# Query and key parts in a decoder kernel: two stored copies and a split load in place of three stored copies

**Trace summary.** The page is one execution under the profiler, slowest core; times in us unless marked ns, Lnnn a source line. Parts: engine busy times, 40 slices in busy tenths (PEclk is TensorE's granted clock), DMA queues, the critical chain, the costliest instruction groups (busy, mean ns, idle before and its releaser), DMA issues. The chain is left out here.

```text
span 2084.7 us, 26302 instructions
## 1 busy us (share of the span) xinstructions
PE 1537.4 (74%) x8836; PEld 980.7 (47%) x8858; DVE 1170.9 (56%) x2242; ACT 875.2 (42%) x1096; POOL 295.9 (14%) x331
## 2 busy tenths in 40 slices
PE   7937888638887546999376279999532399999993
PEld 4622332313332325887132123333322399999993
DVE  3638885648883323111477367775122377777774
ACT  2204777205776211111433125556221366666661
POOL 0010000010001203443000100000203222222221
PEclk9967999857999667999688679999765599999997
DMA  7553330252330053775301322220024667777763
GB/s 242 213 176 57 65 75 17 81 122 47 72 67 9 21 204 93 187 178 123 111 13 48 93 44 58 51 47 17 18 73 135 188 193 216 209 213 211 216 197 91
DMA packets 197102, 233.96 MB, mean 112 GB/s; under 512 B 27152, under 2 KB 143760, under 8 KB 197008
## 3 DMA queue, kind: packets, MB, share of 16 engines
q1 hardware_dynamic: 180640, 212.04, 35.5%
q0 software_dynamic: 14304, 18.65, 5.4%
q10 hardware_dynamic: 2064, 2.10, 0.3%
HBM read 168.32 MB, written 64.01 MB: 111 GB/s over the span
## 5 line engine op out<-in xcount | busy, mean ns | idle before, releaser
L1965 PE MATMUL mx_ps<-mx_x_hi,mx_up_hi 128*128 128x256 f32 x736 | 206.9, 281 | 12.7 <-DVE mx_x_lo L2064 12.7
L822 DVE CUSTOM_DVE_ANT_0 x1a_masked<-x1a_ps,mask_q 128x512 f32<-128x512 f32 x256 | 166.5, 688 | 81.7 <-PE x1a_ps L711 81.0
L1965 PE MATMUL mx_ps<-mx_x_hi,mx_up_lo 128*128 128x256 f32 x736 | 206.7, 281 | 0.0
L1965 PE MATMUL mx_ps<-mx_x_lo,mx_up_hi 128*128 128x256 f32 x736 | 206.7, 281 | 0.0
L825 DVE TENSOR_REDUCE x0a_shift<-x0a_ps 128x1 fp32r<-128x512 f32 x256 | 164.7, 685 | 35.5 <-PE x0a_ps L711 26.8
L825 DVE TENSOR_REDUCE l0a_shift<-l0a_ps 128x1 fp32r<-128x512 f32 x256 | 164.7, 685 | 33.5 <-PE l0a_ps L711 24.7
L795 ACT ACTIVATE x1a_probs<-x1a_ps 128x1024 f32<-128x1024 f32 x128 | 124.4, 1022 | 121.9 <-PE x1a_ps L727 121.9
L795 ACT ACTIVATE l0a_probs<-l0a_ps 128x1024 f32<-128x1024 f32 x128 | 123.9, 1022 | 96.6 <-PE l0a_ps L723 94.0
L795 ACT ACTIVATE x0a_probs<-x0a_ps 128x1024 f32<-128x1024 f32 x128 | 123.8, 1022 | 72.5 <-PE x0a_ps L723 69.8
L1965 PEld LDWEIGHTS mx_ps<-mx_x_hi,mx_up_hi 128*128 128x128 f32 x736 | 139.7, 190 | 13.1 <-issue 13.1
L2056 DVE TENSOR_TENSOR mx_up_lo<-mx_staged,mx_up_hi 128x1024 fp32r<-128x1024 f32 x92 | 112.0, 1218 | 52.0 <-ACT mx_up_hi L2007 51.1
(11 more groups left out here) (342 smaller groups left out, 2961.0 us busy)
## 6 DMA issues: line engine op xcount, KB each, us to landing
mx_staged<-in_L_ffn_gate_up_w SPq DMA_DIRECT2D x184, 256.0 KB, 4.1
mx_staged<-in_L_ffn_down_w SPq DMA_DIRECT2D x46, 512.0 KB, 5.9
ee_up<-in_L_ffn_w SPq DMA_DIRECT2D x32, 512.0 KB, 4.9
x_k<-pr_x_hi SPq DMA_DIRECT2D x32, 256.0 KB
ee_down<-in_L_ffn_w SPq DMA_DIRECT2D x16, 512.0 KB, 3.8
l0a_q<-q_parts SPq DMA_DIRECT2D x32, 192.0 KB, 4.7
l0a_k<-l_k SPq DMA_DIRECT2D x32, 192.0 KB, 5.2
x0a_q<-q_parts SPq DMA_DIRECT2D x32, 192.0 KB, 4.7
```

The source lines that it names most:

```text
L822: nc.vector.tensor_tensor_reduce(masked[:, j], ps[:, bank], masks[0][:, sc], 1.0, LEAST, ALU.add, ALU.max, largest[:, m:m + 1]).then_inc(m ...
L1965: last = nc.tensor.matmul(ps[:, 2 * (pair % 2) + which, f * SLOTS:(f + 1) * SLOTS], w[:, par, pair, k, which, cols], x[:, par, k], start=( ...
```

**Starting point.**

- median of 3 runs: 2092.06 us (2089.08 to 2092.69)
- profiled execution, its own time: 2086.75 us
- its span: 2084.7 us
- mean granted TensorE clock: 0.863
- busy share PE / DVE / ACT: 74% / 56% / 42%
- transfers of the queue that SyncE fills: 180640 packets, 212.04 MB
- HBM read, written: 168.32 MB, 64.01 MB
- projections stage: ends at about 144 us
- three attention stages: begin at about 144, 442 and 1187 us

**Reference program.**

```python
q = x @ Wq (+ bq)      # layer 0 cross attention also rotates q and k
k = ctx @ Wk (+ bk)
scores = einsum('bhqd,bhkd->bhqk', q, k) / 4
attn = softmax(scores) # the last attention adds a causal mask
out = einsum('bhqk,bhkd->bhqd', attn, v)
```

**Modification.** Each part is stored once: 32 rows a head (hi, lo) in device memory in place of 48. The attention stage makes the third 16 rows by a second load of the hi rows: for q the rows hi, lo and then hi; for k the rows hi and then hi, lo. A group takes eight loads in place of four, with the same bytes. The counts that the semaphores are waited for follow.

```diff
-def store_heads(sp, dst, order, parts, m, b, stored):
-    for r, part in enumerate(order):
+def store_heads(sp, dst, parts, m, b, stored):
+    for r, part in enumerate(parts):
         sp.dma_start(dst[m * P // HD:(m + 1) * P // HD, r * HD:(r + 1) * HD, b * S:(b + 1) * S],
-                     parts[part].bitcast(FP32)).then_inc(stored, 16)
+                     part.bitcast(FP32)).then_inc(stored, 16)
...
-                    store_heads(sp, l0_q, (0, 1, 0), (q_hi[:, par, m], q_lo[:, par, m]), m, b, q_stored[par])
+                    store_heads(sp, l0_q, (q_hi[:, par, m], q_lo[:, par, m]), m, b, q_stored[par])
...
-                store_heads(sp, l0_k, (0, 0, 1), (k_hi[:, par], k_lo[:, par]), 0, b, k_stored[par])
+                store_heads(sp, l0_k, (k_hi[:, par], k_lo[:, par]), 0, b, k_stored[par])
...
-                    store_heads(sp, x1_k, (0, 0, 1), (x1_hi[:, par, m], x1_lo[:, par, m]), m, b, x1_stored[par])
+                    store_heads(sp, x1_k, (x1_hi[:, par, m], x1_lo[:, par, m]), m, b, x1_stored[par])
...
-                    sp.dma_start(q4[half, 2 * g:2 * g + 2].bitcast(FP32),
-                                 q_parts[g * GH + j:(g + 1) * GH:2, :, b * S:(b + 1) * S].rearrange("h r t -> r h t"))\
-                      .then_inc(heads_loaded[g], 16)
-                    kv = k_parts[g * 2:g * 2 + 2] if rep == 2 else k_parts[g * GH + j:(g + 1) * GH:2]
-                    sp.dma_start(k4[half, 2 * g:2 * g + 2].bitcast(FP32),
-                                 kv[:, :, b * S:(b + 1) * S].rearrange("h r t -> r h t")).then_inc(heads_loaded[g], 16)
+                    first = j * HALF
+                    heads = slice(g * GH + j, (g + 1) * GH, 2)
+                    for to, of in ((slice(first, first + 2 * HD), slice(0, 2 * HD)),
+                                   (slice(first + 2 * HD, first + ROWS_H), slice(0, HD))):
+                        sp.dma_start(q4[to, 2 * g:2 * g + 2].bitcast(FP32),
+                                     q_parts[heads, of, b * S:(b + 1) * S].rearrange("h r t -> r h t"))\
+                          .then_inc(heads_loaded[g], 16)
+                    kv = slice(g * 2, g * 2 + 2) if rep == 2 else heads
+                    for to, of in ((slice(first, first + HD), slice(0, HD)),
+                                   (slice(first + HD, first + ROWS_H), slice(0, 2 * HD))):
+                        sp.dma_start(k4[to, 2 * g:2 * g + 2].bitcast(FP32),
+                                     k_parts[kv, of, b * S:(b + 1) * S].rearrange("h r t -> r h t"))\
+                          .then_inc(heads_loaded[g], 16)
...
-    q_parts = scratch("q_parts", [NH, 3 * HD, T])
-    l0_k, x0_k, x1_k = scratch("l0_k", [NH // 2, 3 * HD, T]), scratch("x0_k", [NH, 3 * HD, T]), scratch("x1_k", [NH, 3 * HD, T])
+    q_parts = scratch("q_parts", [NH, 2 * HD, T])
+    l0_k, x0_k, x1_k = scratch("l0_k", [NH // 2, 2 * HD, T]), scratch("x0_k", [NH, 2 * HD, T]), scratch("x1_k", [NH, 2 * HD, T])
```

More of the change, by code:

```diff
@@ L126, in _ @@
                     sp.wait_ge(x0_lo_done, 2 * b + m + 1)
-                    store_heads(sp, x0_k, (0, 0, 1), (x0_hi[:, par, m], x0_lo[:, par, m]), m, b, x0_stored[par])
+                    store_heads(sp, x0_k, (x0_hi[:, par, m], x0_lo[:, par, m]), m, b, x0_stored[par])
                 for m in range(2):
                     sp.wait_ge(x1_lo_done, 2 * b + m + 1)
-                    store_heads(sp, x1_k, (0, 0, 1), (x1_hi[:, par, m], x1_lo[:, par, m]), m, b, x1_stored[par])
+                    store_heads(sp, x1_k, (x1_hi[:, par, m], x1_lo[:, par, m]), m, b, x1_stored[par])
                 if b + 2 < B:
@@ L134, in _ @@
             for par in range(2):
[L135 to L138, removed]
+                sp.wait_ge(q_stored[par], 64 * (B // 2))
+                sp.wait_ge(k_stored[par], 32 * (B // 2))
+                sp.wait_ge(x0_stored[par], 64 * (B // 2))
+                sp.wait_ge(x1_stored[par], 64 * (B // 2))
         @block.tensor
@@ L229, in _ @@
                 if b >= 2:
-                    act.wait_ge(q_stored[par], 96 * (b // 2))
+                    act.wait_ge(q_stored[par], 64 * (b // 2))
                 nc.scalar.activation(q_hi[:, par], banks(b, Q), ACT.Copy).then_inc(q_hi_done, 1)
@@ L236, in _ @@
                 if b >= 2:
-                    act.wait_ge(k_stored[par], 48 * (b // 2))
+                    act.wait_ge(k_stored[par], 32 * (b // 2))
                 nc.scalar.activation(k_hi[:, par], banks(b, K)[:, 0], ACT.Copy).then_inc(k_hi_done, 1)
@@ L243, in _ @@
                 if b >= 2:
-                    act.wait_ge(x0_stored[par], 96 * (b // 2))
+                    act.wait_ge(x0_stored[par], 64 * (b // 2))
                 for m in range(2):
@@ L250, in _ @@
                 if b >= 2:
-                    act.wait_ge(x1_stored[par], 96 * (b // 2))
+                    act.wait_ge(x1_stored[par], 64 * (b // 2))
                 for m in range(2):
@@ L265, in _ @@
                 if b >= 2:
-                    dve.wait_ge(q_stored[par], 96 * (b // 2))
+                    dve.wait_ge(q_stored[par], 64 * (b // 2))
                 nc.vector.tensor_tensor(q_lo[:, par], banks(b, Q), q_hi[:, par].bitcast(FP32), op=ALU.subtract)\
@@ L270, in _ @@
                 if b >= 2:
-                    dve.wait_ge(k_stored[par], 48 * (b // 2))
+                    dve.wait_ge(k_stored[par], 32 * (b // 2))
                 nc.vector.tensor_tensor(k_lo[:, par], banks(b, K)[:, 0], k_hi[:, par].bitcast(FP32), op=ALU.subtract)\
@@ L295, in _ @@
                 if b >= 2:
-                    dve.wait_ge(x0_stored[par], 96 * (b // 2))
+                    dve.wait_ge(x0_stored[par], 64 * (b // 2))
                 for m in range(2):
@@ L326, in _ @@
                 if b >= 2:
-                    dve.wait_ge(x1_stored[par], 96 * (b // 2))
+                    dve.wait_ge(x1_stored[par], 64 * (b // 2))
                 for m in range(2):
@@ L386, in _ @@
                     sp.wait_ge(lo_done, 2 * b + m + 1)
-                    store_heads(sp, dst, (0, 1, 0), (hi[:, b % 2, m], lo[:, b % 2, m]), m, b, stored[b % 2])
+                    store_heads(sp, dst, (hi[:, b % 2, m], lo[:, b % 2, m]), m, b, stored[b % 2])
             for par in range(2):
-                sp.wait_ge(stored[par], 96 * (B // 2))
+                sp.wait_ge(stored[par], 64 * (B // 2))
         @block.gpsimd
@@ L461, in round_heads @@
                 if b >= 2:
-                    act.wait_ge(stored[b % 2], 96 * (b // 2))
+                    act.wait_ge(stored[b % 2], 64 * (b // 2))
                 for m in range(2):
@@ L531, in split_heads @@
                 if b >= 2:
-                    dve.wait_ge(stored[b % 2], 96 * (b // 2))
+                    dve.wait_ge(stored[b % 2], 64 * (b // 2))
                 for m in range(2):
@@ L635, in load_heads @@
                 for j in range(2):
-                    half = slice(j * HALF, j * HALF + ROWS_H)
-                    sp.dma_start(q4[half, 2 * g:2 * g + 2].bitcast(FP32),
-                                 q_parts[g * GH + j:(g + 1) * GH:2, :, b * S:(b + 1) * S].rearrange("h r t -> r h t"))\
-                      .then_inc(heads_loaded[g], 16)
-                    kv = k_parts[g * 2:g * 2 + 2] if rep == 2 else k_parts[g * GH + j:(g + 1) * GH:2]
-                    sp.dma_start(k4[half, 2 * g:2 * g + 2].bitcast(FP32),
-                                 kv[:, :, b * S:(b + 1) * S].rearrange("h r t -> r h t")).then_inc(heads_loaded[g], 16)
+                    first = j * HALF
[11 more added lines that the diff above has]
+                          .then_inc(heads_loaded[g], 16)
             def load_aug(i):
@@ L706, in max_scores @@
                 if pair == 0 and sc == 0:
-                    pe.wait_ge(heads_loaded[i % NG], i // NG * 64 + 64)
+                    pe.wait_ge(heads_loaded[i % NG], i // NG * 128 + 128)
                 banks = [free_bank(("max", k, j)) for j in range(2)]
```

**Estimate beforehand.** The prediction took compute to pace the projections until their end, with leftover stores as the tail. From 2092 us it took 16 for the projections and 4.7 for two other tails, added 4 for loads: 2076 us, range 2068 to 2086.

**Effect.** Change in run time: -1.0%.

| | before | after |
|---|---|---|
| median | 2091.32 us (4 runs) | 2067.66 us (2063.67 to 2069.64, 4 runs) |
| profiled execution, its own time / span | 2086.75 / 2084.7 us | 2063.67 / 2061.6 us |
| ratio after to before | | 0.9895 (95%: 0.9876 to 0.9914) |
| HBM written | 64.01 MB | 52.48 MB |

What follows compares the result with a forecast made beforehand.

Steps and rivals of the forecast that it cites:

- the main mechanism: Where the projections store their rounded parts: compute paces the stage until its end, then leftover stores; fewer stores save 16 us there.
- Projections, forecast 16 us: Projections stage: four stores instead of a backlog follow compute, so it ends near 128 us, 16 us saved.
- The step that compute keeps its own pace there: Projections: TensorE is busy for all of a 30 us stretch at full clock, so fewer stores can't shorten that part.
- the tail: End of the projections: four stores follow 118.5 us and take 9.6 us, against 11.9 for six in the rotated-query stage.
- a store as the 1.17 us of one issue: Projections: SyncE needs 1.17 us per 256 KB store, so a block's stores take 16.4 us instead of 24.6.
- whether the backlog would be gone afterwards: Projections: with 14 stores a block instead of 21, over 25 us of compute, no backlog before the last block ends.
- The two other tails, forecast 4.7 us: Rotated-query stage and time layer: each drops two stores of 1.17 us from its tail, 4.7 us saved together.
- The loads, forecast as 4 us lost: Three attention stages: four more loads ahead of the first scores cost 1.4 us each, 4 us in all.
- SyncE's slack of 5 us a group: Steady part of attention: SyncE waits 79.9 us in 16 times for the maxima; 1.9 us more issuing fits.
- The sum: Whole kernel: 2092 - 16 - 4.7 + 4, about 2076 us.

**Why the prediction was right, and where some of its terms were off.**

**The main cause.** The forecast was 2076 us (2068 to 2086), a saving of 16 in all; the measured median is 2067.66 us, 0.3 us under that range, and by the ratio to the 2092 us that the forecast starts from it is 2070, a saving of 22. The direction and the main mechanism, fewer stores left over after compute, held. The kernel before stored q and k at the rate its transfers allowed, and went on storing for some 22 us after compute had ended. Its windows show the rate, at nearly the same share whether TensorE works or stands still:

```profile
100.00:110.00 10.00, 10.00 (x38) 5.96 (x37) 7.84 (x10) 2.66 (x4) 0.00 (x0) 1.00 0.53 206
110.00:120.00 10.00, 10.00 (x48) 7.49 (x46) 7.92 (x22) 1.90 (x3) 0.00 (x0) 1.00 0.53 203
120.00:130.00 10.00, 0.37 (x2) 0.00 (x0) 1.22 (x1) 0.00 (x0) 0.00 (x0) 0.62 0.53 204
130.00:140.00 10.00, 0.00 (x0) 0.00 (x0) 0.00 (x0) 0.00 (x0) 0.00 (x0) 0.50 0.51 197
```

A 256 KB store at 204 GB/s takes 1.285 us. Issuing is not the limit: in the kernel after SyncE issues the same store in 0.56 us when little is queued, and in the kernel before in 1.17. Dropping 28 of 84 such stores in the projections let the transfers keep up with compute, and the next stage began at 127.5 in place of 144.2 us: 16.7 of the 23.1 us between the two spans. With the stores reduced and the loads left at four a group the kernel took 0.9898 of the time before, with the whole change 0.9895, and with the loads alone split 0.9999 (0.9984 to 1.0013). With the third stores put back in three of the four blocks, in the places they had, it took 0.9932. So the stores are the cause, shown by taking them out and by putting them back.

**Projections, forecast 16 us, measured 16.7.** The step that compute keeps its own pace there, whatever is stored, held: TensorE is 30.00 us busy in 30 both before and after, and the last remainder came at the same time. So did the tail: the next stage began 9.2 us after the first of the last two remainders (118.3 us), where 9.6 had been forecast for four stores. The margin is that of one profile each: the run with the split loads alone, with the stores of before, ended its projections 2.5 us earlier than the profile before, so the same gain read from it would be 14.2 us.

**What that step left out.** The forecast took the stage before as paced by compute until its end, and counted a store as the 1.17 us of one issue: 24.6 us for a block's 21, which fit into 25 us of compute. At 1.285 us they take 27.0, more than the 25.9 us of a block (in the kernel after, SyncE issues the first q store of the last two blocks at 76.17 and 102.09 us). So the queue of the kernel before was behind from the second block on: after 50.4 us SyncE issues each transfer within 0.5 us of the end of the one before it until the last store is out, and when the last block's q remainder is computed, at 102.2 us, its first store waits until 106.14:

```profile
50.40 0.56 SPq L45 DMA_DIRECT2D q_parts<-pr_q_hi  x1
...
101.02 1.21 DVE L267 TENSOR_TENSOR pr_q_lo<-pr_ps,pr_q_hi 128x1024 fp32r<-128x1024 f32 x1
...
106.14 2.38 SPq L45 DMA_DIRECT2D q_parts<-pr_q_hi  x1
```

Two runs of the kernel after with stores put back show what that backlog is worth. With the third stores put back in blocks 0 to 2 (21 stores, in the places they had before) the first attention began at 135.2 us, against 127.5 with none and 144.2 with all; with only block 3's seven put back, into separate tensors, it began at 133.2. So the 21 early stores are worth 7 to 8 us of the tail although compute ran beside them: they leave a backlog. They take 27.0 us of transfer, so most of it was hidden, but not all. The forecast of 16 us survived this, since it read the tail before from the trace and asked only whether the backlog would be gone afterwards, and it was: SyncE then issued the last block's first q store at 102.1 us, as soon as it was computed.

**The two other tails, forecast 4.7 us, measured 5.4 to 6.1.** VectorE's idle time before the second attention fell by 2.5 us and before the third by 3.6, for two stores fewer each. Over the profiles of all eight kernels of this case it is 11.2 and 10.6 us with three stored copies and 8.6 and 7.8 with two, so 2.6 and 2.8 us less: 1.3 to 1.4 us a store, where 1.17 had been counted from SyncE's issue rows. The issue time was shorter than what a store took to transfer.

**The loads, forecast as 4 us lost, measured as 0.9 us or none.** Twice as many loads were expected to delay the first scores of each attention stage by 1.4 us, and this step failed: "Four more put up to 1.9 us ahead of the first scores; the bytes are the same, so I count 1.4". In the traces the first scores followed the start of the three attention stages by 8.05, 8.17 and 7.91 us before and by 8.59, 7.98 and 8.43 after, 0.9 us in all; with the split alone they followed by 8.08, 7.65 and 7.72, and the total did not change. The last of the eight loads is issued 1.8 us later, but a smaller load lands sooner. The page's medians from issue to landing show it, before and then after (columns: count, size, us to landing):

```profile
l0a_q<-q_parts SPq DMA_DIRECT2D x32, 192.0 KB, 4.7
```

```profile
l0a_q<-q_parts SPq DMA_DIRECT2D x32, 128.0 KB, 3.5
```

The Trainium skill's page "DMA: Bandwidth & Descriptors", section "Anatomy of one DMA — SWDGE (gpsimd) path", says of that path that the fixed part of about 2 us is mostly the confirmation of the last write and that many descriptors can be emitted before their cost shows. These loads are issued by SyncE, not on that path; what agrees with it here is that twice as many loads, landing in 3.5 us in place of 4.7, cost nothing together. How the landing time is made up, no run here shows. In the steady part the forecast was that SyncE's slack of 5 us a group would take up the added issuing, and that held: its wait for the maxima fell from 79.9 to 48.9 us in the second attention, and the stage did not become longer.

**The sum.** 2092 - 16 - 4.7 + 4 gave 2076 us; with the measured terms it is 2092 - 16.7 - 6.1 + 0.9, about 2070, near the 2067.66 measured. The loads, counted 3 us too dear, make up most of the difference to the forecast, and the stores, priced too low, the rest. What is left is within what stages vary by. The largest such variation: the second attention was 4 us shorter after, and TensorE's granted clock came back sooner in it. The windows show it 38 to 48 us after the stage's first VectorE instruction, before and after:

```profile
480.00:490.00 10.00, 9.94 (x42) 3.06 (x36) 5.78 (x10) 3.88 (x4) 0.00 (x0) 0.50 0.18 40
```

```profile
460.50:470.50 10.00, 9.11 (x58) 3.13 (x52) 8.15 (x14) 5.89 (x7) 0.05 (x1) 0.88 0.31 70
```

At 0.50 (1.2 GHz) TensorE is busy all the time, and VectorE waits for it. The stage is not always shorter with two stores: the first to the last score matmul of the maxima spanned 192.7 us in the kernel after, but 195.6 before, 195.6 with the stores reduced and the loads whole, and 195.7 in the kernel after with only block 3's third stores put back. So I do not count it as an effect of the change; what brings the clock back sooner was not found.

**What to carry to other kernels.**

In a stage that compute seems to pace, compare the rate of the transfers while compute runs with their rate once it has stopped: if both are the same, the queue is behind, and early stores lengthen the tail too, as far as their transfer time is more than compute can hide (here 7 to 8 us of 27.0). Size a store by bytes over that rate, not by the time that one issue takes. Splitting a load into two cost nothing here, where the pieces are issued behind one another and the issuing engine has slack.

**What the hardware showed beyond that.**

The stores kept about half of the transfer engines busy: a share of 0.53 at 204 GB/s, with 2 KB packets of 84 ns, where the input loads at 10 to 20 us reached 353 GB/s at a share of 1.10:

```profile
10.00:20.00 10.00, 6.49 (x12) 2.97 (x13) 0.00 (x0) 1.22 (x2) 0.00 (x0) 1.00 1.10 353
```

The Trainium skill's page "DMA: Bandwidth & Descriptors", section "Why a DMA increments its semaphore by 16 and not by 1", says that such a transfer uses the largest number of engines up to 16 that divides the slowest dimension of both sides. The destination's slowest dimension is 8 heads here, so 8 of 16; by that rule, the share of 0.53 agrees. A store shaped to use all sixteen, and nothing else, was not run.

The run with the third copies in tensors of 16 rows a head, where eight heads make 128 equally spaced rows, came nearest to it: the share rose to 0.65, yet the rate fell to 195 GB/s, from 215 with the same stores among rows of 48 (both between 60 and 100 us), the 2 KB packets of that stretch took 109.5 ns on average in place of 86.1, and the projections ended 7.5 us later. A higher share did not mean more bytes. The median packet took 84 ns in both; 8.2% took 200 ns or more, against 0.7%. Why the packets got longer stays open: the distance between heads alone does not do it (98 ns with 48 rows, 99.5 with 32, when the third store is gone and the queue has pauses), and nothing here tells contention among the engines from an effect of the addresses.
